# Vision tower with routed experts: last block's gate loads on two queues, small one-input operations moved off VectorE

## Chip, cores and metric

One Trainium2 chip, all 8 cores, one program on each; a core takes 8 of the 64 images. The metric is the device time of the slowest core in microseconds, from one launch. It is measured in several runs, and one more execution is recorded by the profiler.

## What is computed

All in float32. Only the parts that the text needs are shown.

```python
h = patches(x) @ W.T + b                       # 64 images, 196 tokens, 192 channels
n = layernorm(h)                               # (h - mean) / sqrt(var + 1e-5)
q, k, v = split_heads(n @ qkv_w.T)             # 12 heads of 16
attn = softmax(q @ k.T + bias_by_distance(q))  # relative position, few distance classes
h = h + (attn @ v) @ proj_w.T + proj_b
n = layernorm(h)
shared = square(relu(n @ w_fc_sh)) @ w_proj_sh
scores = sigmoid(n @ router_w.T)               # 8 experts
idx = top_k(scores + balance_bias, 2)
tw = scores[idx]; tw = tw / (tw.sum(-1) + 1e-20)
combine = (one_hot(idx) * tw[..., None]).sum(1)
y = square(relu(n @ w1[e])) @ w2[e]            # every expert e, on every token
h = h + shared + sum_e combine[:, e] * y_e
```

## The kernel before

A core works on four pairs of images; a pair has 392 tokens in 4 tiles of 98 rows. Tokens lie on partitions for the norms and the routing, and along the free dimension for the products. All experts are computed for all tokens: the hidden layer is 12 tiles of 128 rows (3 for each 2 experts), plus two tiles for the shared expert. Each hidden tile is multiplied by a gate: the combine weight of its expert for each token, spread over the tile's rows.

Each engine has a list of its own, written out in the program. The common clock is a count H of half steps, two for each unit of attention (a unit is two heads of one image, 24 half steps for a pair). In each half step an engine does its part of the attention and then those pieces of the other work that tables give to this H: TENSOR, SCALAR, VECTOR and POOL (lines 78 to 157; POOL is GpSimd). The engines wait for each other by semaphores alone, so an engine that is late holds its own list, in order.

The last layers are done in blocks of tiles: BLOCKS (line 71) has one block for each of the first three pairs (0 to 2) and two of two tiles, 3 and 4, for the last pair. The first norm has blocks of its own, FIRST_BLOCKS.

What the change and the steps of the prediction touch:
- The attention. TensorE makes the scores of two heads (L1313); VectorE adds bias (L1046, four times for a head) and takes the minimum with the bias block that GpSimd writes (L653, at most two heads ahead), at L1061; ScalarE takes the exponential (L831); TensorE transposes (L1325); ScalarE copies the transposed tile (L850). The inverse of the sums is taken on VectorE (L1094) and spread by ScalarE (L843) and TensorE (L1352).
- A norm. VectorE aggregates mean and variance (`moments_of`, L987), adds EPS (L990) and negates the mean (L991); GpSimd takes the power -0.5 (L637) and multiplies by it (L639); ScalarE normalises (L777, L783); TensorE transposes (L1245).
- The routing of a block (`route` on VectorE and on GpSimd). ScalarE writes exp(-logit) (L877); VectorE adds 1 (L1109) and inverts (L1110); GpSimd adds the balance bias (L683); VectorE finds the two best (L1116, L1121) and turns their numbers into floats (L1123); GpSimd makes the mask (L687 to L693); VectorE sums, adds 1e-20 (L1127) and inverts (L1128); GpSimd makes the combine weights, 16 copies (L698); TensorE transposes them (L1398); ScalarE copies them to `comb_t` (`combt_out`, L886).
- The gates of a block (`load_gates` on SyncE, lines 588 to 604): 16 DMAs, four for each pair of experts, which spread rows of `comb_t` over the partitions. They count on one semaphore for each pair of experts, `gates_in`, for all blocks: block f waits for 64 (f + 1). So `combt_out` of a block waits until all gates of the block before it have landed. SyncE's queue also stores the outputs (L609) and loads x (L571).
- The hidden tiles. TensorE makes a tile (L1255), ScalarE takes the ReLU (L894), GpSimd squares it (L714) and multiplies by the gate (L724). In block 4, VectorE does tiles 3, 5, 7, 9, 10 and 11 instead, in two operations (L1138, L1141). TensorE multiplies by the second weights: L1422, in the last pair L1438.
- Banks. The products go to PSUM banks in a ring, whose order `bank_plan` (lines 286 to 314) works out ahead. From the end of the attention on it has six banks; a product waits until the engine that empties its bank's last use has done so. In the last pair, tile 9 of block 3 takes the bank of tile 4 of that block.

In ScalarE's list the copy of block 4's combine weights stands before the ReLU of block 3's tile 4.

## Time and profile before

| | us |
|---|---|
| median of 3 runs | 369.25 |
| lowest and highest run | 364.98, 370.02 |
| profiled execution, its own time | 369.35 |
| its span on the slowest core (5) | 367.6 |
| span on the other cores | 360.7 to 363.1 |

The profile shows one execution. A span runs from a core's first instruction to its last. Engines: PE is TensorE's matmuls, PEld its weight loads, DVE VectorE, ACT ScalarE, POOL GpSimd, SPq the queue of SyncE. In a timeline a row has its start in us, how long it lasted, engine, line, operation, what it writes and reads, and how many instructions are merged in it (xN); in brackets stands how long the engine was idle before it, and what ended that. PEclk is the granted clock of TensorE, as a share of 2.4 GHz.

### The profile page before, as it was taken

To read this page: it belongs to the slowest core of one execution; us is meant where nothing else is said; L and a number is where in the kernel's file an instruction comes from. 1 tells how busy PE (TensorE), PEld (TensorE's weight loads), DVE (VectorE), ACT (ScalarE), POOL (GpSimd) and SP (SyncE) were. 2 spreads that over 40 slices of the span, in tenths; PEclk is the share of its full clock that TensorE was granted. 3 is DMA by queue.
4 is the path that set the end of the run, shared out by engine and by line. 5 is a ranking of instruction groups with operands and counts; after the bars stand their busy time and mean duration, and the time that the engine had idled before them with its cause. 6 is when DMAs were issued, how large, how long until landed. Compare 5 with 4: busy or idle time off the path is not lost.

```text
span 367.6 us, 8218 instructions; the slowest of 8 cores (360.7 to 367.6 us)
## 1 busy us (share of the span) xinstructions
PE 335.5 (91%) x2658; PEld 294.7 (80%) x2658; DVE 249.8 (68%) x1078; ACT 215.0 (59%) x718; POOL 180.3 (49%) x300
## 2 busy tenths in 40 slices
PE   7696889888998899979999999999999989998996
PEld 5585878676887678957998888898888859998996
DVE  0668779699788688996688778878799812430220
ACT  1224667888679578845747788845687834323200
POOL 3231434454244257696221479932317797317950
PEclk9968999998799699998999999999999969999999
DMA  7993122200000001800000017300000280024300
GB/s 198 291 341 126 35 66 68 66 3 3 1 2 0 3 1 44 208 15 0 3 3 0 3 30 191 79 2 1 3 0 3 70 205 26 0 59 130 111 16 16
DMA packets 15402, 22.22 MB, mean 60 GB/s; under 512 B 2618, under 2 KB 12348, under 8 KB 15104
## 3 DMA queue, kind: packets, MB, share of 16 engines
q1 hardware_dynamic: 15360, 21.71, 21.4%
q8 instruction: 21, 0.34, 0.4%
q14 instruction: 21, 0.17, 0.1%
HBM read 10.86 MB, written 1.20 MB: 33 GB/s over the span
## 4 chain that ended last, share of the span: by engine, by line
PE 61%; DVE 12%; ACT 9%; issue 5%; SPq 5%; POOL 4%; DMA 3%; DVEq 0%; ACTq 0%; POOLq 0%
PE bank L1255 16%; PE bank L1422 11%; PE bank L1325 8%; PE bank L1264 5%; PE bank L1313 5%; PE bank L1438 5%; PE bank L1341 4%; PE bank L1365 4%; DVE bank L1046 3%; ACT probs L831 3%; DVE bank L1061 2%; ACT xn L777 2%; DMA low_rows<-in_low_rows 2%; POOL hid L714 2%; POOL rstd L637 1%
## 5 line engine op out<-in xcount | busy, mean ns | idle before, releaser
L1046 DVE SCALAR_TENSOR_TENSOR bank<-masks,diff,bank 98x112 f32<-98x112 uint8 (+1 forms) x384 | 106.4, 344 | 6.9 <-PE bank L1313 6.8
L831 ACT ACTIVATE probs<-bank,neg_max 98x196 f32<-98x196 f32 x192 | 80.6, 432 | 26.0 <-DVE neg_max L1061 26.0
L653 POOL TENSOR_TENSOR own_bias<-ident,diff 98x196 f32<-98x196 f32 x96 | 49.6, 521 | 85.4 <-DVE neg_max L1061 71.5
L1061 DVE CUSTOM_DVE_ANT_0 bank<-bank,own_bias 98x196 f32<-98x196 f32 x192 | 66.2, 384 | 0.1
L1255 PE MATMUL bank<-x2t,w_fc 128*128 128x392 f32 (+1 forms) x350 | 63.2, 330 | 1.3 <-ACT hid L894 1.2
L1422 PE MATMUL bank<-w_out,hid 128*98 128x192 f32 x336 | 62.6, 337 | 1.5 <-POOL hid L724 1.5
L1325 PE MATMUL bank<-ident,probs 98*98 98x98 f32 x384 | 53.0, 263 | 8.8 <-ACT probs_t L850 8.6
L850 ACT COPY probs_t<-bank 98x392 f32<-98x392 f32 x96 | 47.3, 493 | 20.4 <-PE bank L1325 20.2
L1255 PEld LDWEIGHTS bank<-x2t,w_fc 128*128 128x128 f32 x350 | 55.0, 196 | 3.8 <-issue 2.2
L1422 PEld LDWEIGHTS bank<-w_out,hid 128*98 128x98 f32 x336 | 54.4, 170 | 3.9 <-POOL hid L724 2.5
L1325 PEld LDWEIGHTS bank<-ident,probs 98*98 98x98 f32 x384 | 37.8, 132 | 18.6 <-ACT probs_t L850 10.8
L831 ACT ACTIVATION_READ_ACCUMULATOR probs<-bank,neg_max 98x1 f32 x192 | 40.5, 211 | 0.0
L714 POOL TENSOR_TENSOR hid<-hid 128x392 f32<-128x392 f32 (+1 forms) x54 | 38.1, 728 | 1.7 <-ACT hid L894 1.7
L724 POOL TENSOR_TENSOR hid<-hid,late_gates 128x392 f32<-128x392 f32 (+1 forms) x44 | 38.0, 885 | 0.4 <-DMA late_gates<-comb_t 0.2
L1264 PE MATMUL bank<-w_tok,x 128*98 128x192 f32 x192 | 36.4, 346 | 1.4 <-DMA x<-in_x 1.4
L1264 PEld LDWEIGHTS bank<-w_tok,x 128*98 128x98 f32 x192 | 32.7, 177 | 2.9 <-DMA w_tok<-in_w_tok 2.0
L894 ACT ACTIVATE hid<-bank 128x392 f32<-128x392 f32 (+1 forms) x54 | 23.4, 448 | 19.0 <-PE bank L1255 18.9
L1313 PE MATMUL bank<-k,queries 32*98 32x196 f32 x384 | 29.8, 272 | 4.6 <-ACT probs L831 4.5
L1313 PEld LDWEIGHTS bank<-k,queries 32*98 32x98 f32 x384 | 21.5, 162 | 15.2 <-ACT probs L831 7.4
L1255 PE MATMUL bank<-xt,w_qk 128*128 128x392 f32 (+1 forms) x150 | 27.9, 334 | 2.7 <-DVE k L1026 1.4
L637 POOL TENSOR_TENSOR rstd<-var_eps,minus_half 98x4 f32<-98x4 f32 (+1 forms) x10 | 9.0, 902 | 41.7 <-DVE minus_mean L991 41.7
L1255 PEld LDWEIGHTS bank<-xt,w_qk 128*128 128x128 f32 x150 | 23.8, 199 | 4.5 <-DVE k L1026 1.5
(105 smaller groups left out, 425.4 us busy)
## 6 DMA issues: line engine op xcount, KB each, us to landing
x<-in_x SPq DMA_DIRECT2D x16, 294.0 KB, 4.2
late_gates<-comb_t SPq DMA_DIRECT2D x21, 196.0 KB, 3.3
late_gates<-comb_t SPq DMA_DIRECT2D x32, 98.0 KB, 2.8
hid<-in_w_fc SPq DMA_DIRECT2D x1, 1792.0 KB, 12.1
w_out<-in_w_out SPq DMA_DIRECT2D x1, 1344.0 KB
out<-x SPq DMA_DIRECT2D x8, 147.0 KB
w_tok<-comb_t SPq DMA_DIRECT2D x8, 98.0 KB, 2.6
probs<-in_w_qk SPq DMA_DIRECT2D x1, 768.0 KB, 8.5
```

Source lines behind the costliest of these rows:

```text
L653: pool.tensor_tensor(blocks, ident[0:HALF, 0:HALF].unsqueeze(1).to_broadcast([HALF, 2, HALF]), diff[:, 2 * img:2 * img + 2, of:of + 1].to_ ...
L714: pool.tensor_tensor(tile, tile, tile, ALU.mult).then_inc(squared, 1)
L724: pool.tensor_tensor(tile, tile, gates(i)[:, columns_of(f)], ALU.mult).then_inc(hid_by_pool, 1)
L831: last = nc.scalar.activation(probs[:, U % PROB_BUFS, e, half, :], scores[0:HALF, half * TOKENS:(half + 1) * TOKENS], ACT.Exp, bias=neg_ma ...
L850: nc.scalar.copy(probs_t[:, U % SPREAD_BUFS, jt, :], bank[PROBT][0:HALF, 0:PT]).then_inc(probst_in, 1)
L1046: nc.vector.scalar_tensor_tensor(out=sc, in0=masks[:, half, m, lo:hi], scalar=diff[:, 2 * img + half, of:of + 1], in1=sc, op0=ALU.mult, op ...
L1061: nc.vector.tensor_tensor_reduce(out=minus, in0=minus, in1=own_bias[:, first:first + TOKENS], scale=1.0, scalar=3.0e38, op0=ALU.add, op1=A ...
L1255: last = nc.tensor.matmul(out_ap, left[0:rows], right[0:rows], start=i == 0, stop=i == len(terms) - 1)
L1264: last = nc.tensor.matmul(to[0:HALF, (t % 2) * C:(t % 2 + 1) * C], x[:, t, kt, :], w_tok[:, kt, :], start=kt == 0, stop=kt == KX - 1)
L1313: last = nc.tensor.matmul(to[e][0:HALF, half * TOKENS:(half + 1) * TOKENS], queries[both[e], g, rows], k[both[e], part, g, keys], start=pa ...
L1325: last = nc.tensor.transpose(to[0:HALF, first:first + HALF], probs[:, U % PROB_BUFS, e, half, jt * HALF:(jt + 1) * HALF], ident[0:HALF, 0: ...
L1422: last = nc.tensor.matmul(to[0:HALF, second * C:(second + 1) * C], tile[:, t * HALF:(t + 1) * HALF], weights, start=i == 0, stop=i == len( ...
```

## The change

1. The last block's gates are issued by two queues: SyncE issues those of expert pairs 1 and 3, ScalarE those of pairs 0 and 2, right behind its copy to `comb_t`. They count on four semaphores of their own, so ScalarE's copy of the last block doesn't wait for the gates before it.
2. The additions of EPS and of the minus sign in a norm go from VectorE to GpSimd. VectorE waits before it aggregates until the norm of an earlier block with the same tiles is done.
3. The addition of 1 becomes a reduction over pairs (exp(-logit), 1) in a new tile that is set to 1 at the start. The addition of 1e-20 is dropped: the sum runs over a ninth element that holds it, set once at the start. The conversion of the best experts' numbers goes to GpSimd. GpSimd has two memsets more at the start.

```diff
@@ -72,6 +72,7 @@
 PIECES = (0, 2, 4, 6, 7, 8)
 WHOLE = 3
 
+LAST_BLOCK = len(BLOCKS) - 1
 FIRST_BLOCKS = ((0, 0, 2), (0, 2, 2), (1, 0, 4), (2, 0, 4), (3, 0, 4))
 FIRST_PIECES = (0, 1, 2, 4, 6, 8)
 FINISHING = ("inv", "o", "proj", "h2", "norm2", "x2t", "shared", "logits", "route", "combt", "fc", "squares", "y", "last")
@@ -399,13 +405,14 @@
         o = sb("o", [128, 2, GROUPS, PT])
 
 
-        routes = sb("routes", [HALF, 5, TILES, EXPERTS])
+        exp_one = sb("exp_one", [HALF, TILES, EXPERTS, 2])
+        routes = sb("routes", [HALF, 4, TILES, EXPERTS])
         picked = sb("picked", [HALF, TILES, EXPERTS])
         top = sb("top", [HALF, TILES, 8])
         top_at = sb("top_at", [HALF, TILES, 8], u32)
         top_no = sb("top_no", [HALF, TILES, 8])
-        kept = sb("kept", [HALF, 2, TILES, EXPERTS])
-        weight_sum = sb("weight_sum", [HALF, 3, TILES])
+        kept = sb("kept", [HALF, 2, TILES, EXPERTS + 1])
+        weight_sum = sb("weight_sum", [HALF, 2, TILES])
         comb = sb("comb", [HALF, TILES, COPIES, EXPERTS])
         comb_t = sb("comb_t", [128, PT])
         late_gates = sb("late_gates", [128, RT - EARLY_GATES, PT])
@@ -469,6 +476,7 @@
         routing, combining = sem("routing"), sem("combining")
         comb_ready, combt_ready, combt_in = sem("comb_ready"), sem("combt_ready"), sem("combt_in")
         gates_in = [sem(f"gates_in_{n}") for n in range(EXPERTS // 2)]
+        last_gates_in = [sem(f"last_gates_in_{n}") for n in range(EXPERTS // 2)]
         gated_ready = sem("gated_ready")
         shared_ready, shared_relu, shared_hid = sem("shared_ready"), sem("shared_relu"), sem("shared_hid")
         fc_ready, r_ready, squared, hid_by_pool, hid_by_vector = (
@@ -550,6 +558,27 @@
             if RT * (f + 1) > relus(f, RT):
                 engine.wait_ge(hid_by_vector, RT * (f + 1) - relus(f, RT))
 
+        def load_gates_of(engine, f, n, ready):
+
+            cols = columns_of(f)
+
+            def rows_from(e, rows):
+
+                return comb_t[e:128:EXPERTS, cols].unsqueeze(1).to_broadcast([COPIES, rows // COPIES, PT // TILES * BLOCKS[f][2]])
+
+            e, i = 2 * n, 3 * n
+            engine.dma_start(gates(i)[:, cols], rows_from(e, 128)).then_inc(ready, 16)
+            engine.dma_start(gates(i + 1)[0:64, cols], rows_from(e, 64)).then_inc(ready, 16)
+            engine.dma_start(gates(i + 1)[64:128, cols], rows_from(e + 1, 64)).then_inc(ready, 16)
+            engine.dma_start(gates(i + 2)[:, cols], rows_from(e + 1, 128)).then_inc(ready, 16)
+
+        def gates_loaded(engine, f, n):
+
+            if f < LAST_BLOCK:
+                engine.wait_ge(gates_in[n], 4 * 16 * (f + 1))
+            else:
+                engine.wait_ge(last_gates_in[n], 4 * 16)
+
         def hid_free(engine, f, group):
 
             if f:
@@ -590,18 +619,11 @@
                 sp.wait_ge(combt_in, f + 1)
                 if f:
                     gates_used(sp, min(f, WHOLE) - 1)
-                cols = columns_of(f)
-
-                def rows_from(e, rows):
-
-                    return comb_t[e:128:EXPERTS, cols].unsqueeze(1).to_broadcast([COPIES, rows // COPIES, PT // TILES * BLOCKS[f][2]])
-
                 for n in range(EXPERTS // 2):
-                    e, i = 2 * n, 3 * n
-                    sp.dma_start(gates(i)[:, cols], rows_from(e, 128)).then_inc(gates_in[n], 16)
-                    sp.dma_start(gates(i + 1)[0:64, cols], rows_from(e, 64)).then_inc(gates_in[n], 16)
-                    sp.dma_start(gates(i + 1)[64:128, cols], rows_from(e + 1, 64)).then_inc(gates_in[n], 16)
-                    sp.dma_start(gates(i + 2)[:, cols], rows_from(e + 1, 128)).then_inc(gates_in[n], 16)
+                    if f < LAST_BLOCK:
+                        load_gates_of(sp, f, n, gates_in[n])
+                    elif n % 2:
+                        load_gates_of(sp, f, n, last_gates_in[n])
 
             def store(q, b):
 
@@ -629,10 +651,18 @@
 
             pool.memset(own_bias[:], 0.0).then_inc(constants_set, 1)
 
-            pool.wait_ge(constants_set, 5)
+            pool.memset(exp_one[:], 1.0).then_inc(constants_set, 1)
+
+            pool.memset(kept[:], 1e-20).then_inc(constants_set, 1)
+
+            pool.wait_ge(constants_set, 7)
             def norm_factors(which, n):
 
                 tiles = tiles_of(n) if which else first_tiles_of(n)
+                pool.wait_ge(moments_ready[which], n + 1)
+                pool.tensor_scalar(var_eps[:, which, tiles], moments[:, which, tiles, 1], EPS, None, ALU.add).then_inc(factors_in[which], 1)
+                pool.tensor_scalar(minus_mean[:, which, tiles], moments[:, which, tiles, 0], -1.0, None,
+                                   ALU.mult).then_inc(factors_in[which], 1)
                 pool.wait_ge(factors_in[which], 2 * n + 2)
                 pool.tensor_tensor(rstd[:, which, tiles], var_eps[:, which, tiles], minus_half[:, tiles], ALU.pow).then_inc(rstd_ready[which], 1)
                 pool.wait_ge(rstd_ready[which], n + 1)
@@ -680,23 +710,24 @@
 
                 if part == 0:
                     pool.wait_ge(sig_ready, f + 1)
-                    pool.tensor_tensor(picked[:, of], sig[:, 2, of], b_rt[:, of], ALU.add).then_inc(picked_ready, 1)
+                    pool.tensor_tensor(picked[:, of], sig[:, 1, of], b_rt[:, of], ALU.add).then_inc(picked_ready, 1)
                 if part == 1:
                     pool.wait_ge(top_ready, f + 1)
+                    then(pool.tensor_copy(top_no[:, of], top_at[:, of]))
                     for best in range(2):
                         last = pool.tensor_tensor(hot[:, best, of], expert_no[:, of],
                                                   top_no[:, of, best:best + 1].to_broadcast([HALF, count, EXPERTS]),
                                                   ALU.subtract)
                     then(last)
-                    then(pool.tensor_tensor(kept[:, 0, of], hot[:, 0, of], hot[:, 1, of], ALU.mult))
-                    then(pool.tensor_scalar(kept[:, 0, of], kept[:, 0, of], 0.0, None, ALU.is_equal))
-                    pool.tensor_tensor(kept[:, 1, of], kept[:, 0, of], sig[:, 2, of], ALU.mult).then_inc(kept_ready, 1)
+                    then(pool.tensor_tensor(kept[:, 0, of, 0:EXPERTS], hot[:, 0, of], hot[:, 1, of], ALU.mult))
+                    then(pool.tensor_scalar(kept[:, 0, of, 0:EXPERTS], kept[:, 0, of, 0:EXPERTS], 0.0, None, ALU.is_equal))
+                    pool.tensor_tensor(kept[:, 1, of, 0:EXPERTS], kept[:, 0, of, 0:EXPERTS], sig[:, 1, of], ALU.mult).then_inc(kept_ready, 1)
                 if part == 2:
                     pool.wait_ge(weights_ready, f + 1)
                     if f:
                         pool.wait_ge(combt_ready, f)
-                    pool.tensor_tensor(comb[:, of], kept[:, 1, of].unsqueeze(2).to_broadcast([HALF, count, COPIES, EXPERTS]),
-                                       weight_sum[:, 2, of].unsqueeze(2).unsqueeze(3).to_broadcast([HALF, count, COPIES, EXPERTS]),
+                    pool.tensor_tensor(comb[:, of], kept[:, 1, of, 0:EXPERTS].unsqueeze(2).to_broadcast([HALF, count, COPIES, EXPERTS]),
+                                       weight_sum[:, 1, of].unsqueeze(2).unsqueeze(3).to_broadcast([HALF, count, COPIES, EXPERTS]),
                                        ALU.mult).then_inc(comb_ready, 1)
 
             def shared_square(f, n):
@@ -874,16 +905,21 @@
 
                 act.wait_ge(logits_ready, f + 1)
                 first, count = BLOCKS[f][1:]
-                nc.scalar.activation(sig[:, 0, tiles_of(f)].rearrange("q t e -> q (t e)"),
+                nc.scalar.activation(exp_one[:, tiles_of(f), :, 0].rearrange("q t e -> q (t e)"),
                                      at("logits", f, 0)[0:HALF, first * EXPERTS:(first + count) * EXPERTS], ACT.Exp, scale=-1.0).then_inc(exp_ready, 1)
 
             def combt_out(f):
 
                 act.wait_ge(combt_ready, f + 1)
-                if f:
+                if 0 < f < LAST_BLOCK:
                     for gates_sem in gates_in:
                         act.wait_ge(gates_sem, 4 * 16 * f)
                 nc.scalar.copy(comb_t[:, columns_of(f)], at("combt", f, 0)[:, columns_of(f)]).then_inc(combt_in, 1)
+                if f == LAST_BLOCK:
+                    act.wait_ge(combt_in, f + 1)
+                    gates_used(act, WHOLE - 1)
+                    for n in range(0, EXPERTS // 2, 2):
+                        load_gates_of(act, f, n, last_gates_in[n])
 
             def tile_out(f, i):
 
@@ -980,16 +1016,14 @@
 
             def moments_of(which, n):
 
-                tiles = tiles_of(n) if which else first_tiles_of(n)
+                shared_with = [m for m in range(n) if set(numbers_of(which, m)) & set(numbers_of(which, n))]
+                if shared_with:
+                    dve.wait_ge(norm_ready[which], shared_with[-1] + 1)
                 dve.wait_ge(stats_ready[which], PIECES[n + 1] if which else FIRST_PIECES[n + 1])
                 nc.vector.memset(spacer[:], 0.0)
-                for t in tile_numbers(n) if which else first_numbers(n):
+                for t in numbers_of(which, n):
                     last = nc.vector.bn_aggr(moments[:, which, t, :], stats[:, which, t, :])
                 last.then_inc(moments_ready[which], 1)
-                dve.wait_ge(moments_ready[which], n + 1)
-                nc.vector.tensor_scalar(var_eps[:, which, tiles], moments[:, which, tiles, 1], EPS, None, ALU.add).then_inc(factors_in[which], 1)
-                nc.vector.tensor_scalar(minus_mean[:, which, tiles], moments[:, which, tiles, 0], -1.0, None,
-                                        ALU.mult).then_inc(factors_in[which], 1)
 
             def low_part(out_ap, value, high):
                 return nc.vector.tensor_tensor(out_ap, value, plain(high), ALU.subtract)
@@ -1106,8 +1140,8 @@
 
                 if part == 0:
                     dve.wait_ge(exp_ready, f + 1)
-                    then(nc.vector.tensor_scalar(sig[:, 1, of], sig[:, 0, of], 1.0, None, ALU.add))
-                    nc.vector.reciprocal(sig[:, 2, of], sig[:, 1, of]).then_inc(sig_ready, 1)
+                    then(nc.vector.tensor_reduce(sig[:, 0, of], exp_one[:, of], AX.X, ALU.add))
+                    nc.vector.reciprocal(sig[:, 1, of], sig[:, 0, of]).then_inc(sig_ready, 1)
                 if part == 1:
                     dve.wait_ge(picked_ready, f + 1)
 
@@ -1119,13 +1153,11 @@
                     nc.vector.memset(spacer[:], 0.0)
                     for t in tile_numbers(f):
                         last = nc.vector.max_index(top_at[:, t, :], top[:, t, :], picked[:, t, :])
-                    then(last)
-                    nc.vector.tensor_copy(top_no[:, of], top_at[:, of]).then_inc(top_ready, 1)
+                    last.then_inc(top_ready, 1)
                 if part == 2:
                     dve.wait_ge(kept_ready, f + 1)
                     then(nc.vector.tensor_reduce(weight_sum[:, 0, of], kept[:, 1, of], AX.X, ALU.add))
-                    then(nc.vector.tensor_scalar(weight_sum[:, 1, of], weight_sum[:, 0, of], 1e-20, None, ALU.add))
-                    nc.vector.reciprocal(weight_sum[:, 2, of], weight_sum[:, 1, of]).then_inc(weights_ready, 1)
+                    nc.vector.reciprocal(weight_sum[:, 1, of], weight_sum[:, 0, of]).then_inc(weights_ready, 1)
 
             def gated_square(f, i):
 
```

Left out: `numbers_of(which, n)` gives the tile numbers of a block of either norm; `sig` and `hot` are two slices of two in `routes`; the waits for `gates_in` before L724 and L1138 become `gates_loaded`; the waits for the start's constants go from 5 to 7.

## Rows read from the trace of the kernel before

**Rows 1.** The page of the profile: busy us, share and instructions of each engine
```profile
PE 335.5 (91%) x2658; PEld 294.7 (80%) x2658; DVE 249.8 (68%) x1078; ACT 215.0 (59%) x718; POOL 180.3 (49%) x300
```

**Rows 2.** One source line, L990: VectorE's var_eps, ns min/median/max
```profile
L990 DVE TENSOR_SCALAR var_eps<-moments x10: 168/169/5542, 13.2 to 317.1; 98x4 f32<-98x4 f32 x6, 98x2 f32<-98x2 f32 x4
```

**Rows 3.** Timeline of VectorE, 148 to 166: start, us, what, [idle before]
```profile
155.42 5.54 DVE L990 TENSOR_SCALAR var_eps<-moments 98x4 f32<-98x4 f32 x1
...
162.59 0.45 DVE L1094 RECIPROCAL inv_sum<-prob_sum 98x48 f32<-98x48 f32 x1
```

**Rows 4.** Timeline of GpSimd, 148 to 166, same columns
```profile
155.01 5.92 POOL L724 TENSOR_TENSOR hid<-hid,late_gates 128x392 f32<-128x392 f32 x6
...
161.11 1.04 POOL L637 TENSOR_TENSOR rstd<-var_eps,minus_half 98x4 f32<-98x4 f32 x1 [0.18 <-DVE minus_mean L991]
...
163.18 0.52 POOL L653 TENSOR_TENSOR own_bias<-ident,diff 98x196 f32<-98x196 f32 x1
```

**Rows 5.** Timeline of TensorE, 160 to 186, same columns
```profile
160.69 1.79 PE L1422 MATMUL bank<-w_out,hid 128*98 128x192 f32 x10
...
164.12 0.54 PE L1325 MATMUL bank<-ident,probs 98*98 98x98 f32 x4 [1.65 <-ACT probs_t L850]
...
165.49 1.02 PE L1352 MATMUL bank<-ident,inv_wide 98*128 98x98 f32 x8 [0.83 <-ACT inv_wide L843]
...
166.75 0.60 PE L1313 MATMUL bank<-k,queries 32*98 32x196 f32 x8 [0.24 <-ACT probs L831]
...
167.66 3.07 PE L1422 MATMUL bank<-w_out,hid 128*98 128x192 f32 x10
...
170.52 0.86 PE L1325 MATMUL bank<-ident,probs 98*98 98x98 f32 x4
```

**Rows 6.** Windows of 1 us: busy (count) PE, PEld, DVE, ACT, POOL; PEclk, DMA, GB/s
```profile
168.00:169.00 1.00, 1.00 (x5) 0.91 (x4) 1.00 (x6) 0.35 (x1) 1.00 (x3) 0.50 0.00 0
...
337.00:338.00 1.00, 0.61 (x5) 0.61 (x6) 0.00 (x0) 1.00 (x6) 0.59 (x2) 1.00 0.47 146
```

**Rows 7.** Timeline of TensorE, 300 to 368
```profile
333.65 0.33 PE L1398 MATMUL bank<-ident,comb 98*128 98x98 f32 x2
...
333.77 2.46 PE L1255 MATMUL bank<-x2t,w_fc 128*128 128x196 f32 x20
...
337.39 8.45 PE L1255 MATMUL bank<-x2t,w_fc 128*128 128x196 f32 x70 [1.17 <-ACT hid L894]
...
354.97 9.34 PE L1438 MATMUL bank<-w_out,hid 128*98 128x192 f32 x56
```

**Rows 8.** Timeline of ScalarE, 300 to 368
```profile
336.78 0.32 ACT L886 COPY comb_t<-bank 128x196 f32<-128x196 f32 x1 [5.48 <-DMA late_gates<-comb_t]
...
337.00 1.57 ACT L894 ACTIVATE hid<-bank 128x196 f32<-128x196 f32 x6
```

**Rows 9.** Timeline of SyncE's queue, 300 to 368: the DMAs it issues
```profile
335.18 1.11 SPq L609 DMA_DIRECT2D out<-x  x2
...
337.13 0.54 SPq L601 DMA_DIRECT2D w_tok<-comb_t  x1
...
346.93 0.58 SPq L604 DMA_DIRECT2D late_gates<-comb_t  x1
```

**Rows 10.** Timeline of VectorE, 300 to 368
```profile
316.88 0.15 DVE L987 BATCH_NORM_AGGREGATE moments<-stats 98x2 f32<-98x6 f32 x1
```

**Rows 11.** Timeline of GpSimd, 300 to 368
```profile
317.39 0.70 POOL L637 TENSOR_TENSOR rstd<-var_eps,minus_half 98x2 f32<-98x2 f32 x1 [6.94 <-DVE minus_mean L991]
...
318.16 0.20 POOL L639 TENSOR_TENSOR neg_mean<-minus_mean,rstd 98x2 f32<-98x2 f32 x1
```

**Rows 12.** Groups by line and form: busy us, mean ns, idle before
```profile
L1123 DVE CAST top_no<-top_at 98x16 f32<-98x16 uint32 x2 | 0.4, 214 | 0.1
...
L692 POOL TENSOR_SCALAR kept<-kept 98x16 f32<-98x16 f32 x2 | 0.5, 255 | 0.2
```
**Rows 13.** Waits of TensorE: for whom, us in total, times, longest
```profile
PE bank L1245 <- ACT xn L783: 4.0, 4, 2.1
```

14 lines of the change are left out of this document (8 added, 6 removed).

## The prediction

> **What bounds the kernel now.** I read the page first. TensorE is busy for 335.5 of 367.6 us [rows 1]; only what lets TensorE go on earlier, or stops it, can move the end. So each part below is priced by TensorE's idle time and by its clock. Next I looked in the timelines for the operations that the change touches. One is out of line. L990 on VectorE, an addition of EPS to 98x4 numbers, has a median of 0.169 us over its ten times and a maximum of 5.54 [rows 2], at 155.42 [rows 3]. GpSimd was working without a gap from 155.01 to 160.93 on six products at L724 [rows 4], and L990 ended 0.03 us later, at 160.96. The maximum is 5.5 us on each of the eight cores. VectorE's next scores start only behind it instead of at about 155.4. TensorE has other work until 162.5, then waits 1.65, 0.83 and 0.24 us behind ScalarE, which waited for VectorE [rows 5]. A few microseconds later its clock is at half, the lower of its two levels: 0.50 at 168 us [rows 6], and the same ten L1422 matmuls that took 1.79 us at 160.69 take 3.07 us at 167.66, four transposes 0.86 us, where they took 0.54 at 164.12 [rows 5]. The half clock follows this gap on all eight cores.
>
> The other place is the tail. From 337.39 TensorE runs on, nearly without idle, to 364.3 [rows 7]; its last gap is 1.17 us before 337.39, ended by a ReLU of ScalarE. ScalarE had stood 5.48 us at the copy L886, until the gates of block 3 had landed, and then did six queued ReLUs at once [rows 8]. SyncE had issued these gates, then from 335.18 two stores, then the last block's sixteen gates from 337.13 to 347.5 [rows 9].
>
> **The change part by part.**
>
> *The stall at L990.* It goes, as both one-input operations leave VectorE. What is late next is GpSimd: it still ends its products at 160.93, then has two small operations more, say 0.5 us, then the power (1.04), the product (0.20), a square (0.84) and the bias block for head 50, which started at 163.18 [rows 4] and will start at about 163.6, to end at 164.1. VectorE has then long done heads 48 and 49 (from 155.4, two heads in under 4 us) and waits with head 50; I put its minimum at about 165.0, and the end of ScalarE's two exponentials and of its copy of transposed probabilities at 166.4. TensorE, without gap and at full clock, would come to the transpose that waits for this at 160.69 + 1.79 + transposes 0.5 + spreads 1.0 + scores and transposes 1.0 + products 1.8 = 166.8 [rows 5], less some 0.4 by which these overlap. So GpSimd is just in time, and the whole gap goes: 1.65 + 0.83 + 0.24 = 2.7 us. The half clock goes with it: (3.07 - 1.79) + (0.86 - 0.54) = 1.6 us. Together -4.3 us. Bounds: if head 50 comes 1 us later than I have it and the clock still falls, -1.7; and no more than the gap and the half clock can go, -4.3. The next boundary between pairs, near 235 us, has no such L990 and no such gap, so I take -4.3.
>
> The Trainium skill (SBUF — State Buffer, Who interferes with whom) says that copies, casts and tensor_scalar of VectorE can take the port pair shared with GpSimd, and that the one that comes second is blocked until the other's instruction ends. By one instruction of about 1 us the block would be 1 us, TensorE's gap would not have been there, and its removal would give nothing; the row shows a block through five and more instructions on end, and the row decides. The same section has tensor_reduce never contending on this chip, and the reciprocal at 162.59 ran in 0.45 us beside a busy GpSimd [rows 3, 4].
>
> *The norm chain.* Before, GpSimd's power starts 0.36 us after the last L987 ends (317.03 to 317.39) [rows 10, 11], with both small operations of VectorE in between. Now GpSimd does both: a hop of 0.08, two operations of about 0.2 us that overlap a little (the product L639 on 98x2 takes 0.20 [rows 11], the one-input L692 on 98x16 0.255 [rows 12]), and the wait for its own result, 0.1: 0.55 us. So +0.2 us per norm (bounds 0 and +0.4). There are ten; TensorE waits for the normalised rows in four places, 4.0 us in all [rows 13], and at a fifth, near 320, has no slack. +1.0 us, bounds 0 and +2. The new wait of VectorE on an earlier block's norm is for results many microseconds old: 0, as what stands behind it never sees it. The two extra memsets run in the first 4 us, while TensorE waits for x.
>
> *VectorE's relief.* Each norm gives VectorE 0.3 us back, each routing drops an addition (0.17 [rows 2] and a semaphore wait) and the cast (0.21 [rows 12]), and adds some 0.05 for the reduction over twice the elements. GpSimd gets the cast, about 0.3 with its wait. A routing chain is thus about as long as before (+0.1 - 0.2), and TensorE doesn't stand on it. Between 60 and 125 us VectorE is full in several stretches, so a part of the 0.3 us is seen there: -0.4, bounds 0 and -1.
>
> *The last block's gates.* L886 waits for no gates now: the transposes L1398 end at 333.98 [rows 7], the copy (0.32 [rows 8]) at 334.35. But then ScalarE issues eight DMAs before its ReLU of tile 4. ScalarE issues none in the kernel before. SyncE's rows are the nearest: 0.54 to 0.58 us each and 0.62 from start to start, and the stores, of another size, 0.55 each [rows 9], so the price is the sequencer's per DMA, not the bytes'. Eight are 5.0 us: the ReLU starts at 339.4. By the plan of banks, TensorE has used all six banks after tile 8 at 336.2 [rows 7], and tile 9 takes the bank of tile 4. It goes on at 339.8, not at 337.39: +2.4 us. Bounds: at a price of nothing the 1.17 us goes, -1.2; at twice SyncE's price, +7.4. The gates themselves come sooner (odd pairs on SyncE from 336.4 to 341.4, where the last issue was at 346.93 [rows 9]), but what they release is VectorE's last tiles and GpSimd's, and TensorE's 27 us behind the gap wait for neither. GpSimd is pushed back by the same 2.4 us; its last product ended at 354.3, and TensorE's final 56 matmuls began at 354.97 [rows 7] with that tile among the last, so it has some 6 us.
>
> The gap becomes 3.6 us long. After the one at 162, of 2.7 us in pieces, the clock fell to half; after the 1.17 us here it stayed at 1.00 [rows 6]. I take it that it falls: +1.6 us, the price at 168. Without: 0.
>
> The Trainium skill (DMA: Bandwidth & Descriptors, Issuing engines are not separate DMA queues) says that a second issuing engine saves only sequencer time, usually a small thing. Here it is the larger one: the DMA engines were 0.47 busy at 337 to 338 us while SyncE issued on end [rows 6, 9]. The saving falls on a queue that nobody waits for, and the cost on one that TensorE does wait for.
>
> **Sum.** The profiled execution took 369.35 us, 0.1 above the median of the runs, 369.25. 369.35 - 4.3 + 1.0 - 0.4 + 2.4 + 1.6 = 369.65; less the 0.1: 369.5. Two gains and losses of like size cancel.
>
> **Rivals.**
> 1. *The clock holds in the tail.* For it: after 337.39 TensorE is fully busy, and 1.17 us did nothing. Against it: 3.6 us is longer than any pieces at 162. 369.5 - 1.6 = 367.9.
> 2. *ScalarE's issue is cheap* (well under 0.1 us each). For it: no row shows ScalarE's price. Against it: SyncE's price doesn't depend on size. Then 369.25 - 4.3 + 1.0 - 0.4 - 1.2 = 364.4.
> 3. *The two queues hold each other up (slower).* SyncE issues its last gates, two stores and eight gates from 334 to 341, beside ScalarE's eight. If one piece of hardware makes descriptors for both, each issue of ScalarE takes twice as long: 9.9 us in place of 5.0, TensorE goes on at 344.7. 369.5 + 5.0 = 374.5. It ends above the time before as soon as an issue on ScalarE takes over 0.6 us. Against it: SyncE's price is the same for 49 KB and for 147 KB, so it looks like the sequencer's own time.
> 4. *The first stall isn't worth its gap*: GpSimd, full from 153 to 171, holds head 50 or 51 so long that the gap and the half clock stay. Then 369.5 + 3.4 = 372.9 or so. Against it: the count above leaves it in time, by a few tenths only.
>
> **How the numbers follow.** Forecast 0.45, rival 1 0.20, rival 2 0.15, rival 3 0.12, rival 4 0.08. The likeliest gives 369.5. The range reaches down to rival 2, with the spread of the runs (364.98 to 370.02) for it, and up to short of rival 3: 364.0 to 373.5. 2% is 7.4 us, about what a measurement of this kernel can tell from no change: faster than 361.9 needs rival 2 and the lower bounds of all the rest, 0.08; slower than 376.6 needs rival 3 at its full price or with rival 4, 0.06; within, 0.86.
>
> **What would show it.** Right, if L990 on GpSimd takes 0.2 to 0.3 us and no VectorE operation near 155 us is over 1.2; if TensorE has no gap of over 0.5 us and no half clock from 155 to 175; if ScalarE's queue shows eight DMA issues of about 0.6 us between copy L886's successor and the next ReLU; if TensorE's gap after tile 8 of block 3 is 3 to 4 us, and a stretch of clock 0.50 follows; if GpSimd's power starts 0.5 to 0.6 us after the last aggregation. It is wrong if the gap in the tail is under 1.2 us, if it is over 5, or if TensorE still waits for ScalarE near 162.

## The result, and the profile after

The changed kernel takes 371.18 us (median of 20 executions, 367.9 to 374.44), the kernel before 367.44 (20 executions, 364.8 to 371.17). The ratio is 1.0093, 95% interval 1.0068 to 1.0117: slower by 0.9%, some 3.4 us. The profiled execution took 369.01 us, with a span of 367.2 on core 3. Medians below are over all executions, while ratios leave out those that a lower clock disturbed or that lie over 1.5% above the fastest of their kernel, so the two can differ, by a few tenths of a per cent mostly and by 0.6% for five_ahead_timed, whose ratio rests on six of twelve.

The page of the kernel after (engine, busy us and share; then DMA queues: packets, MB, share):

```profile
PE 333.3 (91%) x2658; PEld 294.0 (80%) x2658; DVE 240.7 (66%) x1048; ACT 214.9 (59%) x718; POOL 186.8 (51%) x327
...
q10 hardware_dynamic: 896, 0.60, 0.6%
```

VectorE lost 9.1 us of busy time against [rows 1], GpSimd gained 6.5, and q10 is ScalarE's new queue. None of this says anything of the time, as TensorE is nearly as busy as before. Timeline of VectorE (start, us, what), for [rows 3, 10]:

```profile
15.68 0.15 DVE L1025 BATCH_NORM_AGGREGATE moments<-stats 98x2 f32<-98x6 f32 x1
15.74 0.26 DVE L987 TENSOR_SCALAR probs<-probs 128x256 f32<-128x256 f32 x1
16.04 0.43 DVE L989 CAST w_qk<-probs 128x512 fp32r<-128x512 f32 x1
16.51 0.69 DVE L991 TENSOR_TENSOR w_qk<-probs,w_qk 128x512 fp32r<-128x512 f32 x1
...
156.41 0.28 DVE L1025 BATCH_NORM_AGGREGATE moments<-stats 98x2 f32<-98x6 f32 x3
156.61 1.09 DVE L1080 SCALAR_TENSOR_TENSOR bank<-masks,diff,bank 98x140 f32<-98x140 uint8 x4
...
310.88 0.25 DVE L1025 BATCH_NORM_AGGREGATE moments<-stats 98x2 f32<-98x6 f32 x2
```

Timeline of GpSimd, for [rows 4, 11]:

```profile
16.01 0.50 POOL L663 TENSOR_SCALAR var_eps<-moments 98x2 f32<-98x2 f32 x1 [12.32 <-DVE moments L1025]
16.59 0.70 POOL L664 TENSOR_SCALAR minus_mean<-moments 98x2 f32<-98x2 f32 x1
17.37 0.73 POOL L667 TENSOR_TENSOR rstd<-var_eps,minus_half 98x2 f32<-98x2 f32 x1
...
156.20 5.93 POOL L755 TENSOR_TENSOR hid<-hid,late_gates 128x392 f32<-128x392 f32 x6
162.22 0.23 POOL L663 TENSOR_SCALAR var_eps<-moments 98x4 f32<-98x4 f32 x1
162.52 0.23 POOL L664 TENSOR_SCALAR minus_mean<-moments 98x4 f32<-98x4 f32 x1
162.83 1.04 POOL L667 TENSOR_TENSOR rstd<-var_eps,minus_half 98x4 f32<-98x4 f32 x1
...
164.90 0.51 POOL L683 TENSOR_TENSOR own_bias<-ident,diff 98x196 f32<-98x196 f32 x1
...
311.22 0.23 POOL L663 TENSOR_SCALAR var_eps<-moments 98x2 f32<-98x2 f32 x1 [3.40 <-DVE moments L1025]
311.53 0.23 POOL L664 TENSOR_SCALAR minus_mean<-moments 98x2 f32<-98x2 f32 x1
311.84 0.71 POOL L667 TENSOR_TENSOR rstd<-var_eps,minus_half 98x2 f32<-98x2 f32 x1
```

At 156.6 VectorE goes straight on to the scores, with no hold, while GpSimd is in its unbroken row of products. But in the normalization at 311 the power starts 0.71 us after the last aggregation ends (311.13 to 311.84), where it was 0.36. In the first normalization of the setup it is 1.54 us on this core (15.83 to 17.37), where it was 0.42: the two small operations take 0.50 us beside VectorE's cast L989 and 0.70 us beside its subtraction L991, against 0.23 elsewhere. Cores 4 and 6 show the same. On the other five cores they fall at another moment, and the chain takes 0.80 to 0.93 us; on core 0 the second of them took 0.37 us beside L987.

Timeline of TensorE, for [rows 5, 7]:

```profile
161.89 1.79 PE L1454 MATMUL bank<-w_out,hid 128*98 128x192 f32 x10
163.51 0.50 PE L1357 MATMUL bank<-ident,probs 98*98 98x98 f32 x4
...
165.54 1.79 PE L1454 MATMUL bank<-w_out,hid 128*98 128x192 f32 x10
...
328.25 2.46 PE L1287 MATMUL bank<-x2t,w_fc 128*128 128x196 f32 x20
334.92 10.22 PE L1287 MATMUL bank<-x2t,w_fc 128*128 128x196 f32 x70 [4.21 <-ACT hid L930]
...
354.26 9.34 PE L1470 MATMUL bank<-w_out,hid 128*98 128x192 f32 x56
```

The gap of 1.65 us and the half clock behind it are gone: the next ten L1454 matmuls take 1.79 us, where they took 3.07. In the tail the gap has grown from 1.17 to 4.21 us, and the 70 matmuls behind it take 10.22 us, not 8.45. Timeline of ScalarE (ACTq is its issuing of DMAs), for [rows 8]:

```profile
328.50 0.33 ACT L917 COPY comb_t<-bank 128x196 f32<-128x196 f32 x1 [2.72 <-PE bank L1430]
328.86 0.60 ACTq L570 DMA_DIRECT2D w_tok<-comb_t  x1
...
330.85 0.88 ACTq L573 DMA_DIRECT2D late_gates<-comb_t  x1
...
333.83 0.60 ACTq L573 DMA_DIRECT2D late_gates<-comb_t  x1
334.53 1.25 ACT L930 ACTIVATE hid<-bank 128x196 f32<-128x196 f32 x5 [5.70 <-issue]
```

Timeline of SyncE, for [rows 9]:

```profile
329.38 1.11 SPq L631 DMA_DIRECT2D out<-x  x2
330.58 0.54 SPq L570 DMA_DIRECT2D late_gates<-comb_t  x1
...
335.31 0.58 SPq L573 DMA_DIRECT2D late_gates<-comb_t  x1
```

The eight issues hold ScalarE from 328.86 to 334.43, 5.6 us, and TensorE waits for the ReLU behind them. The gates are all issued by 335.9, where it was 347.5 before; nobody was short of them. Windows (us, busy of PE, PEld, DVE, ACT, POOL; granted clock, DMA share, GB/s), for [rows 6], and the waits of TensorE, for [rows 13]:

```profile
333.77:339.00 5.23, 4.08 (x19) 4.09 (x20) 0.00 (x0) 2.25 (x8) 4.06 (x8) 0.50 0.47 131
```

```profile
PE bank L1277 <- ACT xn L814: 5.0, 5, 1.8
...
PE bank L1287 <- ACT hid L930: 4.2, 1, 4.2
```

**Where the time went.** I split the traces of all cores at the starts of certain matmuls. *Setup*: first product of x to first scores. *Stall*: from one pair's V products to the next's, around 148 and 176 us. *Norms*: three stretches behind a normalization of a finishing block, V products to router products twice and router products to combination once, each the same on all eight cores to 0.1 us. *Tail*: from block 4's combination to the end of TensorE's last matmul. These four are of one profiled execution each. The last column is the span averaged over cores and over the executions that the ratios use, less the same of the kernel before that ran beside it (for the changed kernel, the one beside ops_only; standard error 0.2 to 0.5); it is steadier than the slowest core.

```
mean of eight cores, us     setup  stall  norms  tail   span, all runs
before                      18.5   28.34  59.6   30.5    -
after                       19.3   23.85  61.0   35.3   +2.8
ops_only                    19.1   23.86  61.0   30.6   -1.9
gates_only                  18.3   28.34  59.6   35.3   +4.7
sync_issues_all             19.6   23.85  61.0   29.7   -2.9
scalar_issues_four          19.5   23.85  61.0   30.7   -2.0
two_products_ahead          18.4   29.15  59.6   30.5   +1.9
five_ahead_timed            18.3   23.76  59.6   30.6   -4.0
norms_on_vector             18.0   28.02  59.9   30.2   -0.2
norms_on_vector_two_ahead   18.1   29.45  59.9   30.3   +1.1
norms_on_vector_five_ahead  18.7   23.77  59.9   30.1   -4.3
one_norm_on_gpsimd          18.1   23.86  59.9   29.7   -4.7
sum_by_reduce               19.0   23.66  60.1   29.6   -3.7
```

The columns leave out two stretches that differ. One is the last: from TensorE's last matmul to VectorE's last addition, which waits for it. VectorE before (core 5, where that matmul ends at 364.31) and after (core 3, where it ends at 363.60):

```profile
364.42 0.56 DVE L1161 TENSOR_TENSOR x<-bank,h 98x384 f32<-98x384 f32 x1 [9.57 <-PE bank L1438]
```

```profile
364.06 0.56 DVE L1193 TENSOR_TENSOR x<-bank,h 98x384 f32<-98x384 f32 x1 [9.92 <-PE bank L1470]
```

It has grown from 0.11 to 0.46 us. From that matmul to the end of the span it is 3.5 to 3.6 us in the four kernels that have both small operations of every normalization on GpSimd (after, ops_only, sync_issues_all, scalar_issues_four), and 3.2 to 3.3 in all others. What makes the 0.3 us isn't shown. The other is the long stretch from the first scores to the V products near 148 us, which is 121.6 to 122.5 us in those four kernels and 121.6 to 123.9 in the ten others, on average 0.7 us shorter (standard error 0.3).

### The profile page after: what moved, and what is told of

Read it like the earlier page. It is cut to its first block, busy times and chain, and to the rows that moved or that the text cites. A ratio compares the mean times of both kernels' runs of the same rounds, so it can differ in the third digit from the quotient of the medians.

```text
span 367.2 us, 8221 instructions; the slowest of 8 cores (361.2 to 367.2 us)
## 1 busy us (share of the span) xinstructions
PE 333.3 (91%) x2658; PEld 294.0 (80%) x2658; DVE 240.7 (66%) x1048; ACT 214.9 (59%) x718; POOL 186.8 (51%) x327
## 4 chain that ended last, share of the span: by engine, by line
PE 62%; ACT 12%; POOL 9%; DVE 8%; issue 5%; DMA 2%; ACTq 1%; SPq 0%; POOLq 0%; DVEq 0%
PE bank L1287 18%; PE bank L1454 10%; PE bank L1357 7%; PE bank L1296 6%; PE bank L1470 5%; PE bank L1345 4%; PE bank L1397 4%; ACT probs L862 4%; PE bank L1373 4%; ACT xn L808 3%; POOL hid L755 3%; POOL hid L745 2%; DMA x<-in_x 2%; POOL rstd L667 2%; DVE bank L1080 2%
## 5 line engine op out<-in xcount | busy, mean ns | idle before, releaser
L1287 PEld LDWEIGHTS bank<-x2t,w_fc 128*128 128x128 f32 x350 | 56.0, 202 | 6.4 <-ACT hid L930 4.4
L1454 PE MATMUL bank<-w_out,hid 128*98 128x192 f32 x336 | 60.2, 328 | 1.0 <-POOL hid L755 1.0
L1357 PE MATMUL bank<-ident,probs 98*98 98x98 f32 x384 | 51.6, 258 | 7.3 <-ACT probs_t L881 7.1
L1454 PEld LDWEIGHTS bank<-w_out,hid 128*98 128x98 f32 x336 | 52.7, 165 | 3.0 <-POOL hid L755 2.0
L1357 PEld LDWEIGHTS bank<-ident,probs 98*98 98x98 f32 x384 | 36.7, 129 | 16.7 <-ACT probs_t L881 9.5
L1287 PE MATMUL bank<-xt,w_qk 128*128 128x392 f32 (+1 forms) x150 | 29.4, 346 | 2.0 <-DVE xt L1033 1.0
L808 ACT ACTIVATE xn<-h,neg_mean,rstd 98x192 f32<-98x192 f32 x32 | 15.2, 542 | 22.5 <-POOL neg_mean L669 22.5
L1287 PEld LDWEIGHTS bank<-xt,w_qk 128*128 128x128 f32 x150 | 25.3, 208 | 3.7 <-DVE xt L1033 1.2
```

The source lines that it names most:

```text
L1287: last = nc.tensor.matmul(out_ap, left[0:rows], right[0:rows], start=i == 0, stop=i == len(terms) - 1)
L1357: last = nc.tensor.transpose(to[0:HALF, first:first + HALF], probs[:, U % PROB_BUFS, e, half, jt * HALF:(jt + 1) * HALF], ident[0:HALF, 0: ...
L1454: last = nc.tensor.matmul(to[0:HALF, second * C:(second + 1) * C], tile[:, t * HALF:(t + 1) * HALF], weights, start=i == 0, stop=i == len( ...
```

## The experiments

**The two parts alone.** ops_only is the changed kernel with the gates as before (SyncE's part of the edit is left out here):

```
-                if 0 < f < LAST_BLOCK:
+                if f:
...
-                if f == LAST_BLOCK:
-                    act.wait_ge(combt_in, f + 1)
-                    gates_used(act, WHOLE - 1)
-                    for n in range(0, EXPERTS // 2, 2):
-                        load_gates_of(act, f, n, last_gates_in[n])
```

> The changed kernel with the gates issued as before (SyncE, one set of semaphores). Theory A (the loss lies in the tail alone; the removed stall is worth its 2.7 us gap and 1.6 us of half clock, less some 0.2 us for each norm): about 3.5 us faster than the kernel before, 364 us for 367.4, no gap of TensorE near 163 us, its gap before the last tiles again about 1.2 us. Theory B (the small operations on GpSimd lengthen the norms by more than the stall was worth): no faster than before, 367 to 369 us, and the pauses of TensorE before the transposes of normalised rows sum to over 7 us instead of 4.

Measured: 366.85 us, ratio 0.9971 (0.9933 to 1.0009), which does not tell it from the kernel before; the mean span is 1.9 us shorter. The signs were those of the first theory, the time lay near the second's. gates_only is the kernel before with these lines and the new semaphores, and nothing else of the change.

> The kernel before with only the last block's gates split over two queues. Theory A: the stall near 155 us stays, and the tail has a gap of about 4.2 us and a stretch at half clock: 4.5 to 5.5 us slower than before, about 372 us. Theory B: the tail's gap is made good by gates that land sooner, so the time is as before, 367 to 368 us.

Measured: 372.29 us, ratio 1.0147 (1.0093 to 1.0202). Its tail, timeline of TensorE:

```profile
339.99 10.37 PE L1276 MATMUL bank<-x2t,w_fc 128*128 128x196 f32 x70 [4.08 <-ACT hid L915]
```

The parts don't touch each other: -1.9 and +4.7 us of span make the +2.8 of the whole. The gates cost all that was lost, and more; the operations gave less than the 4.5 us of the stall stage, and less than the 3.5 expected.

**Who issues the gates.** sync_issues_all is the changed kernel with the copy's wait still gone and the new semaphores kept, but SyncE issues all sixteen:

```
-                    if f < LAST_BLOCK:
-                        load_gates_of(sp, f, n, gates_in[n])
-                    elif n % 2:
-                        load_gates_of(sp, f, n, last_gates_in[n])
+                    load_gates_of(sp, f, n, gates_in[n] if f < LAST_BLOCK else last_gates_in[n])
```

> The changed kernel, but SyncE issues all sixteen gates of the last block; the semaphores of their own stay. Theory A (it is ScalarE's time for eight issues that costs): TensorE's gap before block 3's tile 9 goes altogether, no half clock in the tail, and the time is 4.5 to 6 us under the changed kernel, 4 to 5 us under the one before: 362.5 to 363.5 us. Theory C (it is the later landing of gates or the separate semaphores): the last gates land near 345 us of the trace and VectorE's tiles wait for them, TensorE idles 2 us or more behind a bank of VectorE's, and the time stays above 366 us.

Measured: 365.36 us, ratio 0.9938 (0.9899 to 0.9977). The mean span is 5.7 us under the changed kernel's, as expected, but only 2.9 under that of the kernel before, where 4 to 5 were expected. scalar_issues_four leaves ScalarE only the first pair's four DMAs.

> The changed kernel, but ScalarE issues only the four gates of expert pair 0, SyncE the other twelve. Theory A with a price per issue of 0.6 to 0.7 us and a clock that falls only behind the long gap: TensorE's gap is 4.2 less four issues of 0.7, about 1.4 us, the clock stays at full, and the time is 4 to 4.5 us under the changed kernel (2.8 of gap and 1.6 of clock), about 367 less 3.5 = 363.5 to 364 us. If the cost is one for having a second queue at all, whatever it issues, the gap stays above 3 us and the time above 368.

Measured: 366.48 us, ratio 0.9957 (0.992 to 0.9993): the gap and the clock came as expected, the time is some 2.5 us above. So all three kernels with the normalizations on GpSimd miss by about 2 to 3 us in the same direction. Timelines of TensorE in the tail, sync_issues_all and then scalar_issues_four:

```profile
328.68 9.16 PE L1279 MATMUL bank<-x2t,w_fc 128*128 128x196 f32 x80
338.20 1.36 PE L1279 MATMUL bank<-x2t,w_fc 128*128 128x196 f32 x10 [0.36 <-DVE hid L1165]
```

```profile
335.09 8.06 PE L1286 MATMUL bank<-x2t,w_fc 128*128 128x196 f32 x70 [1.29 <-ACT hid L929]
```

With nothing issued by ScalarE, TensorE runs through 80 matmuls where it stood 1.17 us before; four issues bring a gap of 1.29 back at full clock, and eight make it 4.21 with half clock. The tails are 29.7, 30.7 and 35.3 us. So the semaphores of their own are worth 0.9 us here (30.6 to 29.7; in the kernels with the normalizations on VectorE 0.2 to 0.4, from 30.5), four issues on ScalarE cost 1.0 and eight 5.6.

**How long L990 is held, and what that costs.** The stall stage gave what was predicted, but a trace alone doesn't show that GpSimd's row is the cause. two_products_ahead and five_products_ahead are the kernel before with one row of GpSimd's plan changed. Ahead of the normalization stood eight products in a row; now there are two, or five, and the others follow one head later:

```
-    "fc": ((23, 23, 23, 23, 23, 23, 23, 23, 24, 26, 27, 30),
+    "fc": ((23, 23, 24, 24, 24, 24, 24, 24, 24, 26, 27, 30),    (two)
+    "fc": ((23, 23, 23, 23, 23, 24, 24, 24, 24, 26, 27, 30),    (five)
```

> The kernel before, but of the eight gated products that GpSimd does in one unbroken row ahead of the stalled normalization only two stay ahead of it; the other six are put one half-step later. If L990 is held for as long as GpSimd works without a pause, it now begins after GpSimd's row has ended: about 0.2 us instead of 5.5, and the kernel falls by what the stage with the stall lost in the change, 4.5 us, to about 363.0 us, with no operation changed. Rival, L990 is slow for a reason of its own (its operands, something else on VectorE at that point): it stays near 5.5 us and the time near 367.5. Rival, the six products are then late for the block that needs them: the stall goes but the time falls by less than 2 us, and a wait for hid appears on TensorE after 165.

> As two_products_ahead, with five products left ahead of the normalization and three put later. If the hold lasts to the end of GpSimd's unbroken row, L990 ends when the fifth product ends, near 157.4: about 2.5 us. If one GpSimd instruction at a time is all that can hold it, it is at most 1.2 us. If the length of the row does not matter, it stays at 5.5 us.

Timelines of two_products_ahead on core 3, VectorE, GpSimd and TensorE, then windows of its cores 5 and 3:

```profile
157.32 0.17 DVE L990 TENSOR_SCALAR var_eps<-moments 98x4 f32<-98x4 f32 x1
```

```profile
154.92 2.02 POOL L724 TENSOR_TENSOR hid<-hid,w_tok 128x392 f32<-128x392 f32 x2
...
160.18 6.89 POOL L724 TENSOR_TENSOR hid<-hid,late_gates 128x392 f32<-128x392 f32 x7
```

```profile
161.24 0.57 PE L1422 MATMUL bank<-w_out,hid 128*98 128x192 f32 x2 [2.98 <-POOL hid L724]
```

```profile
161.00:168.00 7.00, 7.00 (x41) 5.58 (x34) 0.00 (x0) 4.17 (x11) 7.00 (x9) 0.51 0.01 2
```

```profile
162.00:169.00 7.00, 7.00 (x70) 5.97 (x68) 1.36 (x5) 5.45 (x15) 7.00 (x9) 1.00 0.01 2
```

five_products_ahead, core 3, VectorE and GpSimd:

```profile
150.24 2.58 DVE L990 TENSOR_SCALAR var_eps<-moments 98x4 f32<-98x4 f32 x1
```

```profile
147.83 2.01 POOL L724 TENSOR_TENSOR hid<-hid,w_tok 128x392 f32<-128x392 f32 x2
149.81 2.98 POOL L724 TENSOR_TENSOR hid<-hid,late_gates 128x392 f32<-128x392 f32 x3
```

The dose answers: eight products hold L990 for 5.53 us, five for 2.58, two not at all (0.17), on every core, and the hold of five ends at 152.82 with the row at 152.79. The length of GpSimd's row sets it. But two_products_ahead took 369.6 us, ratio 1.0049 (1.001 to 1.0088), where 363.0 was expected: its third rival is what happened. Six products one head later are too late, and TensorE stands 2.98 us for them. The stage then is 26.9 us on two cores (3 and 4), where the clock stays full, 28.4 on one and 29.9 to 31.5 on five, the longer ones with some 7 us at half clock (the window of core 5). Five ahead gives the whole 4.5 us, though L990 is still held 2.58 us. That fits [rows 3, 5]: of the 5.54 us only 2.7 reached TensorE, so about 2.8 us of hold are free (an estimate from these two numbers). The timed run of that kernel:

> The kernel of five_products_ahead, timed: of the change it has nothing but a row of GpSimd's plan, three numbers of which are 24 in place of 23. Its one look gave the stage with the stall back whole (23.8 us against 28.3), though L990 still takes 2.6 us. If that holds, it lies 4.5 us under the kernel before: about 363.2 us. Rival: the three products that are now late cost TensorE a wait in most executions, as six did, and the time is above 365.

Measured: ratio 0.9883 (0.9835 to 0.9931), which from the 368.05 us beside it is 363.7. But the median over its twelve executions is 366.1, and eight of them are above the 365 of the rival. The mean span, less sensitive to one late core, is 4.0 us shorter, and 3.7 if only the execution at 407 us is left out. The rival's reason didn't come true: the stage is 23.76 us on all eight cores. What is lost again lies further on. From block 1's router products to the last pair's V products it is 42.4 to 42.5 us on all cores of the kernels before and after, but 44.0 on two cores of this run and 45.6 on core 0, whose clock falls to half there (windows of core 0):

```profile
204.00:210.00 6.00, 6.00 (x44) 5.62 (x44) 4.18 (x31) 4.11 (x15) 2.91 (x9) 1.00 0.00 0
213.00:219.00 6.00, 6.00 (x31) 5.70 (x30) 2.61 (x14) 3.11 (x12) 4.69 (x8) 0.50 0.00 0
```

Four cores of five_products_ahead show the same, and four of sum_by_reduce below. So three numbers of a plan give back the 4.5 us of the stage, and no operation moves, but 0.8 us of it is lost on average in this later stretch, to a clock that didn't fall there before.

**What the normalizations cost.** norms_on_vector is sync_issues_all with both small operations back on VectorE:

```
+                dve.wait_ge(moments_ready[which], n + 1)
+                tiles = tiles_of(n) if which else first_tiles_of(n)
+                nc.vector.tensor_scalar(var_eps[:, which, tiles], moments[:, which, tiles, 1], EPS, None, ALU.add).then_inc(factors_in[which], 1)
+                nc.vector.tensor_scalar(minus_mean[:, which, tiles], moments[:, which, tiles, 0], -1.0, None,
+                                        ALU.mult).then_inc(factors_in[which], 1)
```

> The changed kernel with SyncE issuing all sixteen gates on the new semaphores (365.4 us), and the two one-input operations of each normalization back on VectorE. The stall at L990 comes back (+4.5 in its stage); if the nine other normalizations cost about +0.35 to +0.5 each on the path and +0.8 in the setup, 2.3 us go with them: about 367.5 us, and the setup stage falls from 19.5 to 18.5 us. Rival, the normalizations on GpSimd cost only the +1.0 us of the prediction: about 368.9.

Measured: 366.93 us, ratio 0.9988 (0.995 to 1.0026), nearer to the 367.5 of the theory than to the rival's 368.9. The setup is back to 18.0 us, and the norms column falls from 61.0 to 59.9. So the moved operations cost 1.1 us in three stages and 1.1 in the setup (the mean of the column is 19.4 over the four kernels that have both on GpSimd there, and 18.3 over the eight that have both on VectorE), and the 0.3 us at the end go with them. Of the setup's 1.1 the next stretch seems to make good 0.7. The 0.3 that stay in the norms column (59.9 against 59.6), 0.1 in each of its three stretches, come with the rest of the change; which edit makes them isn't shown. The timeline of VectorE shows the hold again, and on core 3, unlike the seven other cores, it ended in the middle of GpSimd's row, after 3.52 us:

```profile
156.96 3.52 DVE L1017 TENSOR_SCALAR var_eps<-moments 98x4 f32<-98x4 f32 x1
160.40 1.05 DVE L1018 TENSOR_SCALAR minus_mean<-moments 98x4 f32<-98x4 f32 x1
```

Then the next small operation was held for one product's time. What let the first one through isn't shown. But that core is one more dose: the next scores start at 161.37, 4.41 us after the hold began, the pauses of TensorE sum to 1.69 us (0.62, 0.83 and 0.24), so again some 2.7 us were free, and the clock stays full. Its stage is 25.7 us, beside 28.3 to 28.4 on the seven others.

Two kernels take the plans on from there.

> norms_on_vector with the row of two_products_ahead: no operation of a normalization on GpSimd beyond those of before, and no stall. By the theory 365.4 less the 2.3 us that the slower normalizations cost: about 363.1 us, below the changed kernel and below the kernel before. Rival, the normalizations on GpSimd are nearly free: 364.4 or more.

> norms_on_vector (366.9 us) with five products ahead: SyncE issues all sixteen gates on the new semaphores, the normalizations are those of the kernel before, and the hold of 5.5 us is cut to 2.6. About 366.9 - 4.5 = 362.4 us. Rival, the hold of 2.6 us costs what is left of the gain: 364 or more.

Measured: 369.52 us, ratio 1.0047 (1.0005 to 1.0089), and 364.44, ratio 0.99 (0.9836 to 0.9963). The first expectation missed for the reason that two_products_ahead shows, a stage of 29.45 us. The second is 2 us above what I expected, and by its letter the rival's case; but its stage with the hold is 23.77 us, the hold costs nothing there, and its mean span is 4.1 below that of norms_on_vector. The six executions can't tell the two apart.

**Only the held normalization on GpSimd.**

```
+                if (which, n) == (0, 4):
+                    pool.wait_ge(moments_ready[which], n + 1)
+                    pool.tensor_scalar(var_eps[:, which, tiles], moments[:, which, tiles, 1], EPS, None, ALU.add).then_inc(factors_in[which], 1)
```

The other small operation goes with it, and VectorE does both for the nine other normalizations.

> sync_issues_all (365.4 us), with the two small operations on GpSimd for the one normalization that is held up and on VectorE for the nine others. If the stall is worth 4.5 us and the nine others cost some 2 us of it (setup +0.8, the rest +0.3 to +0.5 each), about 363.2 us. Rival, the cost of the moved operations lies in that one normalization, or nowhere: 365 or more.

Measured: 362.68 us, ratio 0.9859 (0.98 to 0.9919), the fastest here and 1.4% under the kernel before. Against sync_issues_all, its mean span is 1.8 us shorter (standard error 0.35). That is the price of the nine others, and the parts above make the same: 1.1 + 0.3 at the end + 1.1 - 0.7 = 1.8.

**Another operation in place of another engine.** sum_by_reduce keeps the sum on VectorE, as a reduction over the variance and a constant beside it; minus the mean stays on GpSimd.

```
+                nc.vector.tensor_reduce(var_eps[:, which, tiles], moments[:, which, tiles, 1:3], AX.X, ALU.add).then_inc(factors_in[which], 1)
```

> sync_issues_all (365.4 us) with the variance plus epsilon made by a reduction on VectorE (over the variance and a constant beside it), and only minus the mean on GpSimd, at the same time. If the hold is one of one-input elementwise operations alone, the reduction takes about 0.2 us beside GpSimd's row, the chain to the power is as short as before, and most of the 2 us comes back: about 363.5 us. Rival, a reduction is held as well: it takes over 5 us at 155 and the time is 367 or more.

Measured: 364.71 us, ratio 0.9911 (0.9878 to 0.9944). Timelines of VectorE and GpSimd:

```profile
157.15 0.16 DVE L1025 TENSOR_REDUCE var_eps<-moments 98x4 f32<-98x8 f32 x1
```

```profile
156.61 5.93 POOL L752 TENSOR_TENSOR hid<-hid,late_gates 128x392 f32<-128x392 f32 x6
162.51 0.23 POOL L661 TENSOR_SCALAR minus_mean<-moments 98x4 f32<-98x4 f32 x1
```

The reduction goes through beside GpSimd's row in 0.16 us: it is the kind of operation that is held, not VectorE. The three stages get 0.9 of their 1.1 us back. The setup stays at 19.0 us, where GpSimd still has one small operation. But only 0.8 us of mean span come back, and not the most part of 2: the stretch before the last pair's V products is 1.4 us longer here than in the kernel before (44.0 or 45.6 us on four cores).

## Why the prediction was right and wrong

The forecast was 369.5 us and 371.18 was measured, but the start was too high: it was made from the 369.25 of three executions, and twenty give 367.44. As a difference it was +0.25 us, and the measured one is about +3.4. So the number came within 1.7 us partly by luck: a start 1.8 us too high stood against a loss 3.2 us too small. By steps:

- *The stall at L990*, -4.3: right, -4.5. GpSimd came to head 50's bias block 2.8 us after its row of products (162.13 to 164.90), where 2.7 was forecast, and TensorE didn't wait for it. The margin of "a few tenths" was enough. That the hold lasts through the row, which the trace suggested against the Trainium skill (SBUF — State Buffer, Who interferes with whom: blocked for the other's instruction), is now shown by the dose: 5.53, 2.58 and 0.17 us. The same section's sentence that tensor_reduce never contends on this chip agrees: 0.16 us.
- *The norm chain*, +0.2 each and +1.0 in all: the mechanism right, the size wrong. It is +1.1 in the three stages, +1.1 in the setup and +0.3 at the end, 2.5 us. From aggregation to power it is 0.71 us, not 0.55: GpSimd's two operations take 0.23 each and another 0.08 before the next, and don't overlap. The setup had no term of its own. On three of eight cores GpSimd's operations are the ones that are slowed there, to 0.50 us beside the cast L989 and 0.70 beside the two-input L991; with the second normalization's 0.35 the chains grow by 1.0 us on average, near the column's 1.1. That looks like the same contention seen from the other side, and the step missed it. The 0.3 at the end had no term either, and its cause is open.
- *VectorE's relief*, -0.4, and the routing as long as before: not settled. The stretch in which the relief was forecast is 0.7 us shorter (standard error 0.3), which may be the relief, or the setup's loss made good. Outside it the 9.1 us less of VectorE's busy time show nowhere, and 0.1 us is lost in each of the three stages, 0.3, for which the forecast had nothing.
- *The gates on ScalarE*, +2.4: right, only larger, +3.0. Eight issues took 0.70 us from start to start and not 0.62 (5.6 us, where 5.0 was forecast). The Trainium skill (DMA: Bandwidth & Descriptors, Issuing engines are not separate DMA queues) calls the issuer's time usually small beside the DMA itself. Here it is the whole loss of the tail: four issues cost 1.0 us of it and eight 5.6.
- *The half clock*, +1.6: right, 70 matmuls in 10.22 us for 8.45, +1.8.

The misses are 1.5 for the norm chain, -0.3 + 0.3 for relief and routing, 0.6 for the gates, 0.2 for the clock and -0.2 for the stall, 2.1 us in all. With the +0.25 of the forecast that makes 2.4, beside +2.8 of mean span (standard error 0.25). Of the signs named ahead two missed their bounds: TensorE's gap is 4.21 us and not 3 to 4, and the power starts after 0.71 us and not 0.5 to 0.6.

Of the rivals, the clock didn't hold (0.50 from 333.77 to 339), and ScalarE's issue isn't cheap. Whether the two queues hold each other up a little is open: SyncE's issues are 0.54 to 0.84 us here, but with ScalarE silent in sync_issues_all, where most are 0.58, two single ones took 1.24 and 1.45. ScalarE's are 0.60 to 0.88, not the double that the slower rival needed. The stall was worth its gap; that rival's time was also worked out too low, as the -4.3 not gained would have made 369.5 + 4.3 = 373.8, not 372.9, and so outside the range.

How much of the setup's loss reaches the end is not shown. The next stretch differs from core to core by 1 to 2 us and more, and is 0.7 us shorter on average where the setup is longer. By the averaged spans the kernels with the longer setup lie 0.9 to 1.4 us above what their other columns add up to, the others -0.1 to +0.5 with two_products_ahead at +1.1; of the difference 0.3 is the stretch at the end. Some 0.4 or 0.5 us are left for the setup.

## What to carry to other kernels

Before an operation is moved to another engine, look at what holds it and for how long: here the hold was set by a row of eight products planned ahead of it, and three numbers of the plan, or one normalization of ten moved, gave in that stage the 4.5 us that moving all ten gave for a price of about 2. A hold costs only what is over the slack behind it (2.8 us here). DMA issues on a computing engine that others wait for are not free: four cost 1.0 us, eight 5.6, the half clock behind the longer gap included. And where a fix delays other work, count that work's due time too: six late products cost more than the stall they removed (29.15 us of stage against 28.34).

## What the runs showed of the hardware

- A small one-input addition on VectorE can be held through a whole row of back-to-back GpSimd instructions: 5.53 us with eight products in the row, 2.58 with five. On one core of one execution it got through in mid-row, after 3.52 us. A reduction at the same place ran in 0.16 us.
- GpSimd's small operations are slowed beside VectorE's large ones: the same addition takes 0.23 us on it, and 0.50 us beside a cast over 512 columns; the change of sign takes 0.70 us beside a two-input subtraction over 512 columns, and 0.37 beside a one-input operation over 256.
- A gap of the same length on the same matmul brought half clock on one core and not on another: in two_products_ahead TensorE stood 2.98 us on both, then had 0.51 for 7 us on core 5 and 1.00 on core 3. One trace of one core thus doesn't tell what a gap costs.
- The half clock can also come where the kernel before had none: between some 200 and 250 us some cores of other kernels lost 1.6 or 3.1 us (44.0 and 45.6 us for 42.4), with 0.50 from 213 to 219 on core 0 of five_ahead_timed.
